# Moving x loads, roots and shift slabs in the head of an adaLN block with local attention and an fp8 FFN

### Which function is being tuned?

```python
mod = (silu(c) @ wmod).reshape(8, 6, 1, 2048)
sa, ca, ga, sb, cb, gb = mod[:, 0], ..., mod[:, 5]
ga, gb = sign(ga) * max(|ga|, 0.25), sign(gb) * max(|gb|, 0.25)   # sign(0) = 1
h = layernorm(x) * (1 + ca) + sa
x = x + ga * local_attention(h, Wq, Wk, Wv, Wo)   # 16 heads, 4 KV heads, causal, window 512
h = layernorm(x) * (1 + cb) + sb
x = x + gb * ffn(h)     # down(silu(gate(h)) * up(h)), weights rounded to fp8, width 6144
```

### What was edited?

Five things are moved, and no product is added or removed:

- the load of x tile 4 waits for the value weights (before: for the last ca slab; only tile 6 waited for the value weights), and the first shift slabs wait until x tile 7 is there;
- the slabs are multiplied behind earlier tiles: the first behind k(1,1), the last behind v 15 (before: behind v 9 and k(3,2));
- the square roots of blocks 2 and 3 are placed one at a time behind single evictions (`ROOTS`);
- VectorE's statistics and normalisation of block 3 are split into pieces between the slab evictions;
- VectorE adds the shift to three blocks of `h` before the bias tiles (before: one block there, one between the first q evictions, two in the attention slices).

```diff
-SA_BEHIND = {("v", 9): 0, ("v", 11): 1, ("k", 2, 1): 2, ("k", 2, 3): 3,
-             ("v", 13): 4, ("v", 15): 5, ("k", 3, 1): 6, ("k", 3, 2): 7}
+SA_BEHIND = {("k", 1, 1): 0, ("k", 1, 3): 1, ("v", 9): 2, ("v", 11): 3,
+             ("k", 2, 1): 4, ("k", 2, 3): 5, ("v", 13): 6, ("v", 15): 7}
+
+ROOTS = {("k", 0, 0): (4, 5), ("k", 0, 1): (6, 7), ("v", 5): (8,), ("v", 6): (9,),
+         ("v", 7): (10,), ("k", 1, 0): (11,), ("v", 9): (12,), ("v", 10): (13,),
+         ("v", 11): (14,), ("k", 2, 0): (15,)}
...
         for n in range(16):
             if n == 4:
-                e.wait_ge(d_wa[3], 16)
-            if n == 6:
                 e.wait_ge(d_wb[0], 16)
...
         load_wb(1, wk, 0)
+        e.wait_ge(d_x[3], 32)
         for i in range(5):
             load_sa(i)
...
                     ln1_evict(16 * (b + 1) + L)
-                if kh == 3 and b < 2:
-                    ln1_block(b + 2)
             if tile in SA_BEHIND:
                 i = SA_BEHIND[tile]
                 column_evict(("sa", i), modc[:, 0, 2 * i:2 * i + 2])
+            if tile == ("k", 0, 3):
+                ln1_block(2)
+
+            if tile == ("k", 1, 3):
+                ln1_chunk(12)
+                ln1_chunk(13)
+                ln1_normal(12)
+                ln1_chunk(14)
+            if tile == ("v", 9):
+                ln1_normal(13)
+                ln1_chunk(15)
+                ln1_normal(14)
+            if tile == ("v", 11):
+                ln1_normal(15)
...
-        for dc in range(16):
-            shift(0, dc)
+        for b in range(3):
+            for dc in range(16):
+                shift(b, dc)
...
         for r in range(4):
-            for dc in range(4 * r, 4 * r + 4):
-                shift(1, dc)
             q_evict(0, r)
         for m in range(NSL):
-            if m < 32:
-                shift(2 + m // 16, m % 16)
+            if m < 16:
+                shift(3, m)
...
             if tile[0] == "v":
                 v_evict(tile[1])
-                if tile[1] == 8:
-                    for n in range(12, 16):
-                        root(n)
-                continue
-            tt, kh = tile[1:]
-            k_evict(tt, kh)
-            if tt < 2 and kh < 2:
-                for n in range(4 * tt + 4 + 2 * kh, 4 * tt + 6 + 2 * kh):
-                    root(n)
-            if tt < 3 and kh >= 2:
+            else:
+                k_evict(*tile[1:])
+            for n in ROOTS.get(tile, ()):
+                root(n)
+            if tile[0] == "k" and tile[1] < 3 and tile[2] >= 2:
+                tt, kh = tile[1:]
```

### What did one profiled run look like?

The page is one execution under the profiler, slowest core; times in us unless marked ns, Lnnn a source line. Parts: engine busy times, 40 slices in busy tenths (PEclk is TensorE's granted clock), DMA queues, the critical chain, the costliest instruction groups (busy, mean ns, idle before and its releaser), DMA issues.

```text
span 3057.4 us, 40749 instructions; the slowest of 8 cores (3049.9 to 3057.4 us)
## 1 busy us (share of the span) xinstructions
PE 2876.5 (94%) x15808; PEld 1379.2 (45%) x15808; DVE 947.3 (31%) x1850; ACT 611.8 (20%) x1158; POOL 159.1 (5%) x144
## 2 busy tenths in 40 slices
PE   1577999998899999999999999999999999999999
PEld 1243555554444444444444444444444444444444
DVE  3343877777766401112322011111111111101111
ACT  1121567775523320000000000000000000000000
POOL 1002000000000000000000000000000000000000
PEclk9988999999999999999999999999999999999999
DMA  9949454539445953674876657677355364825763
GB/s 169 190 83 115 61 75 65 76 44 136 98 147 146 172 73 29 45 65 34 76 86 44 99 75 93 90 98 61 29 39 44 28 49 35 62 21 69 95 84 77
DMA packets 259019, 242.91 MB, mean 79 GB/s; under 512 B 6032, under 2 KB 235536, under 8 KB 252432
## 3 DMA queue, kind: packets, MB, share of 16 engines
q0 software_dynamic: 227728, 146.91, 51.4%
q1 hardware_dynamic: 31104, 93.39, 9.6%
HBM read 500.42 MB, written 37.75 MB: 176 GB/s over the span
## 4 chain that ended last, share of the span: by engine, by line
PE 88%; DMA 4%; DVE 3%; issue 2%; another core or an unknown queue 1%; ACT 1%; DVEq 0%; POOL 0%; ACTq 0%; POOLq 0%; SPq 0%
PE PSf L798 22%; PE PSf L763 22%; PE PSf L755 22%; PE PSf L644 7%; PE PSf L635 5%; PE PSf L729 2%; PE PSf L714 2%; DMA wa<-wmod 2%; PE PSf L692 2%; PE PSf L619 1%; PE PSf L610 1%; DMA sah<-wmod 1%; PE PSf L543 1%; ACT s_p L1177 1%
## 5 line engine op out<-in xcount | busy, mean ns | idle before, releaser
L755 PE MATMUL PSf<-h2b,gu 128*128 128x512 bf16 x3072 | 694.4, 379 | 0.0
L763 PE MATMUL PSf<-h2b,gu 128*128 128x512 bf16 x3072 | 694.4, 379 | 0.0
L798 PE MATMUL PSf<-d,fuse 128*128 128x512 fp8e4 x3072 | 663.4, 379 | 2.3 <-DVE fuse L1039 2.3
L1039 DVE SCALAR_TENSOR_TENSOR fuse<-PSf,gsus,sy 128x512 bf16<-128x512 f32 x192 | 144.2, 751 | 1120.9 <-PE PSf L763 1116.7
L798 PEld LDWEIGHTS PSf<-d,fuse 128*128 128x128 bf16 x3072 | 300.4, 98 | 365.2 <-issue 3.3
L763 PEld LDWEIGHTS PSf<-h2b,gu 128*128 128x128 fp8e4 x3072 | 300.6, 98 | 362.4
L755 PEld LDWEIGHTS PSf<-h2b,gu 128*128 128x128 fp8e4 x3072 | 300.2, 98 | 361.9 <-issue 2.3
L1199 ACT ACTIVATE sy<-PSf,gsus 128x512 bf16<-128x512 f32 x192 | 132.4, 690 | 1487.9 <-PE PSf L755 1487.9
L644 PE MATMUL PSf<-wos,at 128*128 128x512 bf16 x1024 | 231.0, 383 | 0.0
L1081 DVE TENSOR_TENSOR yt<-PSf,gb_b 128x512 f32<-128x512 f32 x64 | 44.3, 692 | 563.5 <-PE PSf L798 532.4
L993 DVE TENSOR_REDUCE negmax<-PSf 128x1 f32<-128x640 f32 (+4 forms) x256 | 188.6, 737 | 54.2 <-PE PSf L702 52.8
(11 more groups left out here) (95 smaller groups left out, 1546.1 us busy)
## 6 DMA issues: line engine op xcount, KB each, us to landing
wb<-wmod POOLq DMA_DIRECT2D x12, 2048.0 KB, 20.6
gu<-gw POOLq DMA_DIRECT2D x24, 1024.0 KB, 18.3
gu<-uw POOLq DMA_DIRECT2D x24, 1024.0 KB, 28.3
d<-dw POOLq DMA_DIRECT2D x48, 512.0 KB, 9.9
xs<-x SPq DMA_DIRECT2D x16, 1024.0 KB, 9.3
x1c<-x SPq DMA_DIRECT2D x16, 1024.0 KB, 7.0
x1s<-x1c SPq DMA_DIRECT2D x16, 1024.0 KB, 4.9
yx<-x1s SPq DMA_DIRECT2D x64, 256.0 KB, 4.7
```

Of the source, the lines that this page charges most:

```text
L755: mm = e.matmul(bank(g % 2 * 2), gu8[:, p % 2, 0, kc, mi * 128:(mi + 1) * 128], h2b[tt][:, kc, :], start=(kc == 0), stop=(kc == 15))
L763: mm = e.matmul(bank(g % 2 * 2 + 1), gu8[:, p % 2, 1, kc, mi * 128:(mi + 1) * 128], h2b[tt][:, kc, :], start=(kc == 0), stop=(kc == 15))
L798: mm = e.matmul(bank(tc), fuse[:, m, tc * 128:(tc + 1) * 128], d8[g % 8][:, mi, :], start=(m == 0), stop=(m == NM - 1))
L1039: e.scalar_tensor_tensor(fuse[:, m, tt * 512:(tt + 1) * 512], bank(g % 2 * 2 + 1), gsus[:, 48 + m:49 + m], sy[:, g % 2, :], ALU.mult, ALU. ...
```

### How fast was the old version?

| | us |
| --- | --- |
| three timed runs: median | 3165.18 |
| lowest, highest | 3062.39, 3223.49 |
| the profiled execution's own time | 3058.95 |
| its span on the slowest core (of 3049.9 to 3057.4) | 3057.4 |
| TensorE busy in the span | 2876.5 (94%) |
| VectorE busy | 947.3 (31%) |
| ScalarE busy | 611.8 (20%) |
| GpSimd busy | 159.1 (5%) |
| TensorE busy from 36 to 315 us, added up | 176.79 of 279 |
| TensorE busy from 315 to 600 us | 275.66 of 285 |

### What happened to the run time?

Run time went down by 0.75%.

The changed kernel took 3039.11 us as the median of nine runs; the profiled one took 3038.95 us, with a span of 3037.4 us on the slowest core (3028.3 to 3037.4). Run beside it, the kernel before took 3062.39 us in the median, and the ratio of the two is 0.9925 with a 95% interval of 0.991 to 0.9939: about 23 us less. The forecast was 3042 us, within 2%, in a range of 3022 to 3064.

A forecast was written before the change was run, and what follows sets the result against it. TensorE was taken to bound the whole kernel, with the change acting in the head. Minus 12, minus 11, minus 2 and plus 8 gave minus 17 from the profiled 3059, so 3042 us, range 3022 to 3064.

The forecast's parts named there:

- The q tiles: Behind a q eviction: shifting three blocks before the bias products removes TensorE's 11.0 us wait there, minus 11.
- The roots taken one at a time: In the head: single roots remove the second normalised-x stop and most of the v eviction wait, minus 12.
- The slab: Sixth slab, behind the q weights: lands near 242, TensorE wants it near 222, waits 17 to 20 against 9.7, plus 8.
- The value weights: In the head: wv, with 15.9 us of waiting, may come up to 4 us earlier, counted as minus 2.
- The first stop for normalised x: In the head: this stop should stay, since its roots keep their place and x now arrives later.
- The way to a slower kernel: In the head: x tiles 4 to 7 come 20 us later, first x stop grows as much, 3065 us; chance of slower 0.03.

### Why was the prediction right, and which of its terms were not?

The changed kernel takes about 23 us less (ratio 0.9925, interval 0.991 to 0.9939). The main cause has two parts, and the first needs the second. First, VectorE no longer shifts a block of h while GpSimd adds the bias to three k tensors: with the shifts' old place alone put back, the kernel lost 12 us (ratio 0.9965, interval 0.995 to 0.998), and in the kernel before, moving those additions from GpSimd to VectorE and nothing else gained 13 (0.9956, 0.9935 to 0.9977). Second, the q weights, and behind them the sixth of the eight slabs of shift weights, are asked for earlier (the q weights at 209.50 us instead of 226.78). So the sixth slab is multiplied at 238.46 instead of 265.12, the head ends 10 us sooner, and the eighth slab, which the shifts need, comes early enough (258.48 instead of 279.09) for 48 shifts to run beside the last key products. Without the early shifts the second part alone still left about 11 us of gain (the 0.9965). The early shifts without the second part were worth little: with the roots' and the slabs' old places both put back, the kernel took 3062.12 and 3063.23 us, where the kernel before had a median of 3066.6; TensorE waited 7.25 us for the bias evictions that stood behind the 48 shifts.

What the second part rests on is when GpSimd may ask for the q weights. They follow the load of the fifth slab in its queue, and that load waits until TensorE has multiplied the third slab, whose buffer it takes. Multiplying the slabs behind earlier tiles brings that product forward, and so do the single roots, by bringing TensorE forward; either is enough. The q weights were asked for at 226.78 us in the kernel before, at 213.46 with the roots alone put back, at 212.52 with the slabs alone put back and at 228.76 with both, and the head ended (the first bias product) at 283.42, 275.83, 274.61 and 286.21, in the changed kernel at 273.34. The x loads were put back in no run, so what they are worth alone isn't shown.

Point by point, by what the forecast said:

- **The q tiles: minus 11. Right, and 2 us too small.** From the first q product to the first attention product it was 28.53 us and is 15.28, 13.25 less. 10.98 is the wait behind the q eviction. The rest goes with the clock: in the old stretch TensorE had stood still, and its granted clock was 0.89 from 284 to 300 us and 0.66 from 300 to 315, between its two levels of 1.2 and 2.4 GHz; in the new one, from 274 to 292 us, with no wait, it was 0.91. The first two q tiles took 8.64 us and the last two 9.07 before; all four took 15.45 after. Busy time of each engine, granted clock and transfers in these stretches, the kernel before and then the one after:

```profile
284.00:300.00 16.00, 11.28 (x143) 6.05 (x139) 13.88 (x9) 0.26 (x1) 13.80 (x5) 0.89 0.73 97
300.00:315.00 15.00, 8.75 (x32) 3.61 (x33) 10.54 (x17) 0.00 (x0) 5.11 (x1) 0.66 1.14 157
```

```profile
274.00:292.00 18.00, 17.87 (x170) 9.20 (x169) 3.15 (x6) 0.18 (x1) 15.89 (x5) 0.91 0.91 121
```

  (stretch, us; busy us of PE, PEld, VectorE, ScalarE and GpSimd, with instructions; then the granted clock as a share of 2.4 GHz, the busy share of the transfer engines, which can read above 1, and GB/s)

- **The roots taken one at a time: minus 12. Wrong as a saving.** TensorE does reach the first key tile of the third block, k(2,0), 14.1 us earlier, and the stops that were named did go: the second stop for normalised x, and the wait behind the v eviction (8.2 to 0.3). But with the roots put back alone, the kernel took 3038.8 to 3041.3 us (ratio 0.9927, interval 0.9884 to 0.997), and over its eight cores the first attention product came 0.7 us later on average: by themselves they are worth next to nothing at the end. What TensorE wins before the sixth slab it spends on waiting for it, and that slab lies behind the q weights, which in the changed kernel follow the last normalised x tile (ready at 208.95, and at 209.26 before). So the step that failed is to price the roots by the waits that they remove: the minus 12 and the plus 8 of the slab were given as two terms, where most of the one is spent in the other. The total is not harmed by that, since the plus 8 was worked out from TensorE's earlier arrival. And the forecast did not say that the roots also do what the slabs' new places do, namely let the q weights go out sooner (with the slabs put back alone about 4 us are lost, with both nearly all).

- **The slab: landing near 242, a wait of 17 to 20 where 9.7 stood, plus 8. Right.** It landed at 238.3 and was waited for 18.07 us, 8.3 more than the 9.74 of before. The landing was forecast 4 us late, mostly because the last x tile was put at about 213 and was ready at 208.95; TensorE was forecast to want it at 222 and was there at 220.4, so the wait came out right. The 27.09 us from issue to landing agree with the 28.84 of before. That the wait is on the path was shown by loading all slabs ahead of the q weights: the bias products came 10.1 us earlier still.

- **Not forecast: 4 us more in the rest of the head.** Minus 14.1 and plus 8.3 make minus 5.8, but the bias products came 10.1 us earlier. From k(2,0) to the bias products, without the waits for slabs, TensorE took 56.5 us before and 52.2 after. Two slab products of about 1 us each had moved ahead of k(2,0). The tiles behind the slab's wait also ran faster: the two key tiles right behind the sixth slab took 8.73 us before, at a granted clock of 0.88 from 265 to 283 us, and the last four key tiles took 13.76 after, at 0.94 from 238 to 273.

- **The value weights: up to 4 us earlier, minus 2. Wrong.** They came 7.55 us earlier (104.72 to 97.17), and nothing of it was left: TensorE waited 8.18 us for the key weights instead of 1.10, and came to the first stop for normalised x at the same time (it went on at 138.91 before, at 138.80 after).

- **The first stop for normalised x stays. Right:** 6.5 us before and after.

- **Not forecast: about 3 us given back.** Of 23.1 us at the first attention product 20.0 are left in the span. The first shift of the fourth block stands ahead of the first row maximum and takes 2.18 us instead of 0.35, as GpSimd's additions end only at 294.96; the third attention slice waits 2.69 us for its exponential, before 0.86, and the five q products behind it take 2.29 us instead of 1.24. VectorE's timeline after shows it:

```profile
292.31 0.69 DVE L935 TENSOR_SCALAR q_fm<-PSf 128x512 bf16<-128x512 f32 x1 [2.76 <-PE PSf L638]
292.92 2.18 DVE L925 TENSOR_SCALAR h<-h,modc 128x512 bf16<-128x512 bf16 x1
295.03 0.27 DVE L1007 TENSOR_REDUCE negmax<-PSf 128x1 f32<-128x128 f32 x1
```

The Trainium skill, page "SBUF — State Buffer", section "Who interferes with whom", says that VectorE and GpSimd share a pair of ports of that memory, that a tensor_scalar in a two-port mode takes the pair, and that "Whoever issues first gets the shared pair for the whole instruction; the other **fully blocks** (not throttle)." The traces agree: the held shift ends within 0.14 us of the end of GpSimd's additions (295.10 and 294.96). The same section says that an instruction with at most one input from that memory, outside those modes, isn't held, and the trace agrees: the q evictions, which read PSUM, took 0.69 us each in the middle of the same additions.

The way to a slower kernel that the forecast named, x tiles 4 to 7 coming 20 us later and lengthening the first stop by as much, did not come (by the forecast's own sum it would have given 3062 us, not the 3065 it named): tiles 4 and 5 were there by 110.45 us and tile 7 by 117.75, when the first slab was asked for, and the roots of these tiles, behind the evictions of the first two k tiles, held the stop as before.

So the total was right within 3 us, by a correct reading of the q tiles and of the wait for the slab. Along TensorE's path the spans differ by minus 14.1 up to k(2,0), plus 8.3 at the slab, minus 4.3 in the rest of the head, minus 13 in the q tiles and plus 3.1 behind them, together minus 20 where minus 17 was forecast. That the 4 us missed in the head and the 3 us given back nearly cancel is luck.

### What carries over to other kernels?

Before adding up removed waits, follow the chain to the next transfer that ends a wait: what an engine gains ahead of it is spent there, unless the gain lets that transfer be asked for sooner, and what counts is when that transfer is asked for and what lies ahead of it in its queue. An elementwise pass of VectorE between two tiles of bf16 in SBUF is best kept out of the stretch in which GpSimd works on such tiles, or the small GpSimd work is given to VectorE (2.65 us instead of 16.34, and 13 us less in all). Where two changes remove the same wait, undoing either shows little (no loss and 4 us here, against nearly all 23 with both); undo both before calling them useless.

### What did the runs show of the hardware that was not expected?

The hold works both ways. With the 48 shifts running (12.68 us, back to back) GpSimd's issue of a weight load took 8.30 us instead of 1.15, in the kernel with the slabs put back; its timeline:

```profile
276.90 8.30 POOL L438 DMA_DIRECT2D wb<-wq  x1 [19.41 <-PE PSf L573]
285.19 1.15 POOL L438 DMA_DIRECT2D wb<-wmod  x1
```

That issue ends at 285.2, 0.8 us after the shifts do. VectorE's addition on the first k tensor, which follows them, took 7.62 us instead of the 0.76 of the changed kernel, while GpSimd issued and then began its own additions. The Trainium skill, page "SBUF — State Buffer", section "SBUF: two separate sides", describes the first of these: a load issued by GpSimd waits while VectorE holds the shared ports, since GpSimd can't write its descriptors; the trace agrees, with 8.30 us. A stretch of many short VectorE instructions, 0.26 us each, is enough: GpSimd did not get its issue done between two of them before they were over.

Also not expected: the same additions (128x2048, bf16) took about 5.4 us each on GpSimd and 0.88 on VectorE, three of them 16.34 and 2.65 us.
